# Routed rows scattered to one fixed region per expert, and the first five expert tiles placed among the last steps of the attention

## The diff under test

The expert inputs get a fixed region per expert in DRAM (1,184 rows, so that it cannot overflow): 9,472 rows of 257 values, filled with zeros by one DMA early in the launch (9.74 MB, counted from the shape). A token's place is now the start of its expert's region plus its rank, so it needs no count of the whole. ScalarE scales the two copies of a row by their gates and adds the target row as value 257, and GpSimd scatters the two copies by indirect DMA. The choice runs in five groups of token tiles, (0,1), (2,3), (4), (5..8), (9,10). After the third group every expert's full halves are known; 5 expert tiles are guaranteed from tokens 0 to 554, and their gather starts when the ten scatters of those tiles have landed. The other 17 expert tiles are indexed after the fifth group. The gate is no longer applied inside the expert (`Silu` without scale, a plain product behind it), and the target of each result row comes out of the gathered row. All engines' orders are written out for the stretch in which the last attention steps and expert tiles 0 to 4 run together. In layer 1, TensorE's `gate(0)` and `up(0)` move ahead by some steps, and parts of VectorE's choice and GpSimd's `skip_sum` move back.

The diff, cut to its core:

```diff
+CHOICES = ((0, 2), (2, 4), (4, 5), (5, 9), (9, NT))
+AHEAD = CHOICES[2][1]                                             # 5
+NA = -(-(2 * AHEAD * W - E * (SLOT - 1)) // (2 * SLOT))           # 5
+CAP = B * Q
+NOWHERE = E * CAP
-        xn_d = nc.dram_tensor("expert_inputs", (NT * W, D + 2), fp32, kind="Internal").ap()
+        xs_d = nc.dram_tensor("expert_inputs", (NOWHERE + 1 + 2 * (W - WL), D + 1), fp32, kind="Internal").ap()
@@ sync, after the loads of the patches
+            sp.dma_start(xs_d[0:NOWHERE, :].rearrange("(p a r) d -> p a (r d)", p=128, r=2),
+                         zeros.unsqueeze(1).broadcast_to([128, CAP * E // 256, 2 * (D + 1)])).then_inc(zeroed, 16)
@@ vector, layer 0: link() is an instruction and a wait for its own end
+                    def locate(k):                    # place = region of the expert + rank
+                        dve.wait_ge(ranked, k + 1)
+                        if k in (2, 4):
+                            link(V.tensor_copy(cnt, count_b))
+                        V.tensor_tensor(n3(p_, g), rank_b..., region_sb..., ALU.add).then_inc(rank_read, 1)
...
+                        ins.then_inc(located, 1)
+                    def index_ahead():                # about 17 linked steps; src_u and tile_expert of tiles 0..4
...
+                    def index_rest():                 # about 24 linked steps; the same of tiles 5..21
...
+                    def targets(i, s):
+                        dve.wait_ge(xi[s], (i - s) * 8 + 16)
+                        V.scalar_tensor_tensor(dst_u[:, ds(i, 1)], xin[s][:, D:D + 1], valid[:, ds(i, 1)], pad[:, ds(i, 1)],
+                                               ALU.mult, ALU.max).then_inc(dst_read, 1)
-                    for i in range(NT + LAST):
+                    for i in range(NT + 4):           # the attention steps as before, and among them
+                        if i == 11: shifted(0) ... softmax(0)
+                        if i == 12: two_largest(0)
+                        if i == 13: shifted(1) ... locate(0); softmax(1)
+                        if i == 14: two_largest(1); shifted(2) ... residual(8); locate(1); softmax(2)
+                    two_largest(2); stat2(8); aggr2(8); scale(9); eps2(8); largest(10); subtract(10)
+                    residual(9); locate(2); index_ahead(); scale(10); weights_in(dve)
+                    copy_gu(0, 0); norm2(8); second_norm(9); residual(10); second_norm(10); copy_gu(1, 1)
+                    norm2(9); targets(0, 0); hidden(0); copy_gu(2, 0); norm2(10); shifted(3)
+                    targets(1, 1); hidden(1); softmax(3); result(0, 0); targets(2, 0); two_largest(3)
+                    copy_gu(3, 1); hidden(2); locate(3); result(1, 1); shifted(4); copy_gu(4, 0); softmax(4)
+                    targets(3, 1); hidden(3); two_largest(4); result(2, 0); locate(4); index_rest()
+                    copy_gu(5, 1); targets(4, 0); hidden(4); result(3, 1)
+                    body(5, 1, None)                  # and so on to tile 21
@@ gpsimd, layer 0
+                    def scatter(t):
+                        s = t % 3
+                        if t == 0:
+                            pool.wait_ge(zeroed, 32)
+                        pool.wait_ge(scaled, t + 1)
...                                                    # and located of its group
+                        for c in range(2):
+                            pool.indirect_dma_start(
+                                xs_d[:, :], bass.IndirectOffsetOnAxis(pos_u[:, c * NT + t:c * NT + t + 1], 0),
+                                stage[s][:, c, :], None).then_inc(scattered[s], 16)
+                    def load(i, s):
+                        if i == 0:
+                            all_scattered(AHEAD)
+                            pool.wait_ge(indexed, 1)
+                            pool.wait_ge(pvd, of(NT - 1))
+                        if i == NA:
+                            all_scattered(NT)
+                            pool.wait_ge(indexed, 2)
+                        if i >= 2:
+                            pool.wait_ge(td0, i - 1)
+                            pool.wait_ge(dst_read, i - 1)
+                        pool.indirect_dma_start(xin[s], None, xs_d[:, :],
+                            bass.IndirectOffsetOnAxis(src_u[:, i:i + 1], 0)).then_inc(xi[s], 16)
-                    for i in range(NT + LAST):
+                    for i in range(NT + 3):           # the attention steps as before
...
+                    scatter(0); gamma(7); root2(8); beta(7); add_norm(7)
+                    for t in range(1, AHEAD):
+                        scatter(t)
+                    load(0, 0); load(1, 1); root2(9); gamma(8); root2(10); beta(8); add_norm(8)
+                    gamma(9); beta(9); add_norm(9); load(2, 0); gamma(10); beta(10); add_norm(10)
+                    load(3, 1); put(0, 0); load(4, 0)
+                    for t in range(5, 9):
+                        scatter(t)
+                    put(1, 1); scatter(9); scatter(10)
+                    load(5, 1); put(2, 0); load(6, 0); put(3, 1)
+                    for i in range(4, NS):
+                        if i + 3 < NS:
+                            load(i + 3, (i + 3) % 2)
+                        put(i, i % 2)
@@ scalar, layer 0
+                    def weighed(t):
+                        s = t % 3
...
+                        if t >= 3:
+                            act.wait_ge(scattered[s], 32 * (t // 3))
+                        A.activation(stage[s][:, :, D], target_sb[:, :, t], ACT.Copy)
+                        for c in range(2):
+                            ins = A.activation(stage[s][:, c, 0:D], keep_row(t), ACT.Copy,
+                                               scale=top[:, t * E + c:t * E + c + 1])
+                        ins.then_inc(scaled, 1)
@@ tensor, layer 0, behind the attention loop (now NT + 4 steps)
+                    project_out(9); probs0(10); rank(2); route_rows(6, 10); probs1(10); turn_kept(7)
+                    weigh(10); route_rows(7, 10); turn_out(10); project_out(10)
+                    turn(0, 0); weights_in(pe); gate(0, 0, e); up(0, 0, e); turn(1, 1); turn_kept(8)
+                    gate(1, 1, e); hid_turn(0); route_rows(8); up(1, 1, e); turn_kept(9); turn(2, 0); down_(0, 0, e_last)
+                    route_rows(9); gate(2, 0, e); hid_turn(1); turn_kept(10); up(2, 0, e); rank(3); turn(3, 1)
+                    down_(1, 1, e_last); route_rows(10); gate(3, 1, e); hid_turn(2); up(3, 1, e); turn(4, 0)
+                    down_(2, 0, e_last); rank(4); gate(4, 0, e); hid_turn(3); up(4, 0, e); down_(3, 1, e_last)
+                    turn(5, 1); body(5, 1, e_last, e)  # and so on to tile 21
@@ the functions choose and experts are gone, with their 22 marking matmuls of the slots
@@ tensor, layer 1
                 probs0(NT - 2)
+                gate(0)
                 probs1(NT - 2)
                 turn_qk(NT - 1)
                 weigh(NT - 2)
+                up(0)
...
-                gate(0)
                 project_out(NT - 2)
-                up(0)
```

More of the change, by code:

```diff
@@ L536, in _ @@
                         run(subtract, i - 5)
+                        if i == 14:
+                            shifted(2)
                         run(eps2, i - 7)
                         run(rotate, i - 4)
-                        run(norm2, i - 7)
-                    return
[L541 to L546, removed]
+                        if i == 11:
+                            softmax(0)
@@ new lines, in _ @@
+                        if i == 13:
+                            locate(0)
+                            softmax(1)
+                        if i == 14:
+                            residual(8)
+                            locate(1)
+                            softmax(2)
+                        run(norm2, i - 7)
+                    two_largest(2)
+                    stat2(8)
+                    aggr2(8)
+                    scale(9)
+                    eps2(8)
+                    largest(10)
@@ new lines, in _ @@
+                    subtract(10)
+                    residual(9)
+                    locate(2)
+                    index_ahead()
+                    scale(10)
+                    weights_in(dve)
+                    dve.wait_ge(p1d, of(NT - 1))
+                    copy_gu(0, 0)
+                    norm2(8)
+                    second_norm(9)
+                    residual(10)
+                    second_norm(10)
+                    copy_gu(1, 1)
+                    norm2(9)
+                    targets(0, 0)
@@ new lines, in _ @@
+                    hidden(0)
+                    copy_gu(2, 0)
+                    norm2(10)
+                    shifted(3)
+                    targets(1, 1)
+                    hidden(1)
+                    softmax(3)
+                    result(0, 0)
+                    targets(2, 0)
+                    two_largest(3)
+                    copy_gu(3, 1)
+                    hidden(2)
+                    locate(3)
```

(274 more changed lines are left out.)

891 lines of the change are left out of this document (337 added, 554 removed).

## The computation

```python
h = tokens(x)                                     # patch embedding, class token, positions
h = h + attention0(layernorm(h))                  # 16 heads of 16, causal within an image
z = layernorm(h)
xf = layernorm(z) * gamma + beta                  # layer 0: 8 experts, 2 per token
probs = clip(softmax(clip(xf @ router.T, -1e4, 1e4)), 1e-8, 1)
p, i = top_k(probs, 2)
for e in range(8):
    xe = xf * gate_of(p, i, e)                    # gate is 0 for tokens that did not choose e
    g, u = split(xe @ gate_up[e].T, 2)            # 2 x 512
    out += (silu(g) * u) @ down[e].T
h = h + z + out
h = h + attention1(layernorm(h))
h = h + experts1(layernorm(h))                    # layer 1: 4 dense experts, skips, convolution over tokens
```

## Where the time went without the edit

| what | value |
|---|---|
| time, median of 3 runs | 539.38 us (538.34 to 539.5) |
| time of the profiled execution | 536.46 us |
| its span in the trace | 534.7 us |
| mean granted TensorE clock | 0.919 of full speed |
| PE busy | 460.3 us (86%) |
| DVE busy | 281.8 us (53%) |
| ACT busy | 214.0 us (40%) |
| POOL busy | 208.0 us (39%) |

### Its profile

How to read it: one execution, slowest core, us unless ns; L and a number is a source line. 1 busy time by engine, 2 the same in 40 slices (tenths; PEclk the granted TensorE clock), 3 DMA queues, 4 the chain that set the end, 5 groups by cost and what they waited for, 6 DMA issues and landing times.

```text
span 534.7 us, 10965 instructions
## 1 busy us (share of the span) xinstructions
PE 460.3 (86%) x3818; PEld 272.1 (51%) x3819; DVE 281.8 (53%) x832; ACT 214.0 (40%) x463; POOL 208.0 (39%) x335
## 2 busy tenths in 40 slices
PE   5899999999751599999999994279999798999996
PEld 3566667666531134444444442136676566566564
DVE  1345776666548443333433431256877756384753
ACT  0344454655320243333333332146556454425331
POOL 3111244435440223333333331434453237139894
PEclk9999999999755599999999999589999977799999
DMA  8865400600002111111111111221300000000000
GB/s 328 302 224 206 165 1 2 256 26 10 18 26 79 31 31 39 41 39 39 39 39 39 39 32 35 71 72 45 110 1 2 2 1 2 0 11 21 23 18 25
DMA packets 13579, 33.34 MB, mean 62 GB/s; under 512 B 2617, under 2 KB 7390, under 8 KB 12382
## 3 DMA queue, kind: packets, MB, share of 16 engines
q1 hardware_dynamic: 11422, 26.95, 14.2%
q0 software_dynamic: 2112, 5.79, 3.5%
HBM read 27.38 MB, written 5.36 MB: 61 GB/s over the span
## 4 chain that ended last, share of the span: by engine, by line
PE 78%; DVE 7%; issue 6%; DMA 3%; ACT 3%; POOL 2%; SPq 0%; DVEq 0%; POOLq 0%; ACTq 0%
PE psum L1814 15%; PE psum L998 9%; PE psum L1843 8%; PE psum L1151 7%; PE psum L977 6%; PE psum L1046 5%; PE psum L1085 5%; PE psum L1200 3%; PE psum L1057 3%; PE psum L1106 3%; PE psum L1823 2%; PE psum L1129 2%; PE psum L1023 2%; DMA work<-expert_outputs 2%; PE psum L1804 2%
## 5 line engine op out<-in xcount | busy, mean ns | idle before, releaser
L1814 PE MATMUL psum<-w_gu,work 128*64 x176 | 85.9, 612 | 2.3 <-ACT work L1625 1.2
L1814 PE MATMUL psum<-work 128*64 128x512 f32 x176 | 85.9, 612 | 0.0
L998 PE MATMUL psum<-wqkv_sb,work 128*111 128x256 f32 (+1 forms) x176 | 70.1, 526 | 1.2 <-issue 0.6
L685 POOL TENSOR_TENSOR work<-work 111x512 f32<-111x512 f32 x22 | 29.0, 1317 | 68.8 <-DVE work L452 45.6
L1589 POOL DMA_INDIRECT expert_outputs<-work,dst_u x22 | 27.7, 1259 | 70.6 <-DVE work L1697 70.6
L679 POOL TENSOR_TENSOR rstd<-veps,halfneg 111x2 f32<-111x2 f32 x22 | 16.3, 743 | 83.3 <-DVE veps L505 79.8
L1650 ACT ACTIVATE work<-psum 128x512 f32<-128x512 f32 x22 | 13.1, 597 | 82.7 <-PE psum L1823 82.7
L1151 PE MATMUL psum<-w_gu 128*111 128x512 f32 x88 | 43.8, 622 | 0.0
L1843 PE MATMUL psum<-w_dn,work 128*64 x176 | 42.6, 385 | 0.8 <-ACT work L1650 0.8
L1843 PE MATMUL psum<-work 128*64 128x256 f32 x176 | 42.6, 385 | 0.0
L1814 PEld LDWEIGHTS psum<-w_gu,work 128*64 128x64 f32 x176 | 22.3, 139 | 37.9 <-issue 35.7
(11 more groups left out here) (182 smaller groups left out, 949.6 us busy)
## 6 DMA issues: line engine op xcount, KB each, us to landing
w_gu<-gate_up SPq DMA_DIRECT2D x9, 1024.0 KB, 5.4
w_dn<-down SPq DMA_DIRECT2D x9, 512.0 KB, 7.4
w_gu<-patches SPq DMA_DIRECT2D x11, 333.0 KB, 3.0
work<-expert_outputs SPq DMA_DIRECT2D x10, 222.0 KB
wqkv_sb<-wqkv SPq DMA_DIRECT2D x2, 768.0 KB, 7.2
expert_inputs<-work SPq DMA_DIRECT2D x11, 111.0 KB
out<-w_gu SPq DMA_DIRECT2D x10, 111.0 KB
w_gu<-tok_w SPq DMA_DIRECT2D x2, 384.0 KB, 3.9
```

The lines of the kernel that those rows point to most:

```text
L685: P.tensor_tensor(cosd[s], cosd[s], sind[s], ALU.add).then_inc(rad, 1)
L998: mm = T.matmul(b_[0:W, 0:w_], xnT[s][:, c * W:(c + 1) * W], wqkv_sb[:, c, o:o + w_], start=c == 0, stop=c == 1)
L1814: mm = T.matmul(b_[r0:r0 + HR, :], xT[s][:, c * R + r0:c * R + r0 + HR], w_, start=c == 0, stop=c == 1)
```

## Timing with the edit

Slower: a run takes 2.5% more time than it did.

The change makes the kernel slower: 550.62 us (median of 4 runs, 550.05 to 550.93) against 538.86 us, a ratio of 1.0247 with a 95% interval of 1.0163 to 1.0331. The profiled execution took 550.93 us, its span 549.1 us, 14.4 us more than before.

A forecast was written before the change was run, and what follows sets the result against it. The prediction took a chain, not an engine, as the bound: first gate near 164 us, tile 5 near 202 instead of 214, a lasting gain of 12 us, layer 1's reorder nothing; 527 us, between 517 and 537.

The forecast's parts named there:

- a chain, and not an engine: Layer 0, 157 to 181.6 us: TensorE works only 3.6 us, at half clock, while VectorE chooses and sorts.
- about 29 us: GpSimd from 161 us to tile 5's gather: twelve scatters 15, eleven norm steps 8, three gathers 3, two result scatters 2.5.
- some waits: Unsized allowance before tile 5, beside GpSimd's 29 us and 8 us until its rows are turned.
- forecast of 202 us: Start of expert tile 5, claimed near 202 us instead of 214, a lasting gain of 12 us.
- 164 us: Start of the first expert gate, claimed near 164 us, some 17 us earlier than before.
- near 140 us: Start of the ten scatters before the first gather, at the end of the attention's steady steps; end near 156.
- 1.26 us: Price of each of the 22 added GpSimd scatters, taken from the present result scatter.
- 8 us for landing, gather and turn: Between the ten scatters' end near 156 us and the first gate near 164; the gather alone 3.0 us.
- The way to the other side: Interleaved stretch: choice and scatters hold each other up, attention's last steps stretch; tile 5 after 217, 542 us; slower 0.11.

## Afterwards

### Why the prediction was wrong

The prediction was 527 us, 12 us faster; the kernel took 550.6 us, 11.8 us slower. The main cause: expert tile 5, the first that needs the rows of the late token tiles, starts 20.1 us later than before (234.42 against 214.32 us), since its gather waits for twelve scatters that start only at 202.7 us, behind a choice for token tiles 5 to 10 that the engines' orders place behind the first expert rows. With the same instructions in another order and a fourth staging buffer tile 5 started at 219.8 us, and the kernel took 539.25 us, a ratio to before of 1.0028 instead of 1.0247.

- That a chain, and not an engine, bounds this part of the kernel held, and it holds for the kernel after too: between its second and its sixth gather, that of tile 5, GpSimd is busy 31.0 of 55.8 us.
- The prediction put "about 29 us" of GpSimd's work between the first gathers and tile 5's. The work was sized right (31.0 us); the step that failed is setting it back to back, with "some waits". GpSimd waits some 25 us in that stretch: 2.8 to 4.6 us at a time for ScalarE's norms of token tiles 8 to 10, 3.8 us for the places of token tiles 5 to 8, 4.5 us for the landing of the last scatter, and about 0.3 us between one transfer and the next. What it waits for could be read in the full diff: ScalarE's norm step of tile 8, `rescale(8)`, stands behind `rows_of(0, 0)`, its copy of the first gathered rows. Reading one engine's list is not enough where each item waits for another engine's list. Of the 32 us by which tile 5 missed its forecast of 202 us, some 19 arose here; the other 14 were there at the first gate.
- The first gate of an expert tile was put at 164 us and came at 177.8. The scatters were to start near 140 us and started at 145.2. The attention's steps had stretched by then: GpSimd's last sum for the rotation starts at 142.4 us instead of 131.6, with the first groups' choice now between TensorE's and VectorE's steps; that the choice is the reason was not tried. Two scatters and a norm later, eight scatters follow back to back, 1.65 us apart, where 1.26 us was taken, and the last lands 4.8 us after its end. With a fourth staging buffer alone the attention ended 5 us earlier and the first gather came no earlier, so it is the scatters and their landing that set this one.
- The landing of a scatter was put among 8 us for landing, gather and turn; from the end of the tenth scatter to the first gate it took 11 us. The Trainium skill, DMA: Bandwidth & Descriptors, section Anatomy of one DMA — SWDGE (gpsimd) path, gives 2.0 us plus the bytes over 436 GB/s for a DMA from GpSimd, an estimate of 2.3 us for 111 rows of 1,028 bytes; the trace does not agree, with a median of 4.8 us from issue to landing.
- The reorder of layer 1 was priced at nothing. It gives 7.5 us in the whole change, and alone in the kernel before it made 530.79 us of 536.99, ratio 0.9891. The page showed a place to look at, the granted clock at 0.7 in slices 33 to 35, but the prediction looked only at layer 0.
- The way to the other side that the prediction named, tile 5 after 217 us because choice and scatters hold each other up, is what happened in the main; that ScalarE's order is the link, it did not name. It was priced at 542 us, 8.6 us too low, and all ways to a slower kernel together were given 0.11.

Ordered well, the overlap still does not pay for itself in these runs. With the late choice, its scaling and its scatters moved ahead, tile 5 starts 5.5 us later than before (219.8 against 214.3), and layer 1's gain makes up for it. TensorE has 36 us of work in the stretch of tiles 0 to 4, but the attention that it overlaps ends 18 us later than before (its last output projection starts at 164.9 us in that kernel, 146.6 before). Whether the choice inside the attention's loop is what costs this was not tried.

### What to carry to other kernels

When two stages are laid into each other by hand, write down for the second chain, too, which engine's queue each of its steps stands in and what stands ahead of it: one step behind a wait for the first chain holds up all that follows. Moving one link of such a chain earlier can show nothing while the next one stays: 552.9 us with the choice moved, and 539.25 us with the scaling, the second index list and the scatters moved as well and a fourth buffer, which without these moves gave 553.7. And time a change's side parts by themselves: here a reorder of a few lines gained 6 us and was hidden under the loss of the rest.

### What the runs showed of the hardware

- An indirect scatter of 111 rows of 1,028 bytes into DRAM costs GpSimd 1.35 us (median) and another 0.30 us to the next one, and lands 4.8 us after its issue (median; 4.3 to 6.0, and up to 9.0 in the run with four staging buffers alone). The gathers of 128 rows of 1,028 bytes land after 2.8 us and the result scatters of 128 rows of 1,024 bytes after 2.9. By the trace's counts the ten scatters ahead of the first gather moved 1,760 packets, 176 each, and the gathers and result scatters of the kernel before 48 each (2,112 in 44). Whether the number of rows, their length or the packets make the difference was not tried.
- The fill of 9.74 MB with zeros took 42.7 us, 228 GB/s, beside the attention, and no engine's wait names it. The attention kept its pace beside it: four of its steps took 45.4 us before (56.33 to 101.74) and after (57.11 to 102.52), by the starts of GpSimd's sums for the rotation.
- In layer 1 of the kernel before, a TensorE pause of 2.9 us was followed by matmuls at half clock (1.2 GHz): the same group of 32 matmuls took 1.95 us right behind it and 1.11 us at 440 us. With the reorder, whose longest such wait is 1.7 us, the time from layer 0's last down projection to the end is 7.5 to 8.1 us shorter; what the pause and what the clock have of it was not separated.
